# Eight-core chain of four blocks: start of the scan stage re-ordered, expert stage with gelu bias on ScalarE and part of the weighing on TensorE

### Which function is being tuned?

```python
# L0_attn: selective scan; INNER = 256 channels, 16 states
xc = conv1d_depthwise(x_s, conv_w, 4 taps, causal) + conv_b
x_s = silu(xc); dt = softplus(dt @ W_dt + b_dt); A = -exp(A_log)
h = exp(dt_t * A) * h + dt_t * b_t * u_t; y = sum_n h * c_t
out = layer_norm(residual + (y_plus_D_u * silu(z)) @ W_out)
# L0_ffn: tree of 8 levels of sigmoid gates, leaf_prob @ leaf_values, Wout
# L1_attn: 4 layers of
Yr = retention(layer_norm(X), 8 heads) + X
X = gelu(layer_norm(Yr) @ W1[i]) @ W2[i] + Yr
# L1_ffn: 8 experts, one chosen per token
gates = softmax(xf @ Wg + bg); idx = argmax(gates)
h = gelu(einsum('th,ehi->tei', xf, W1) + b1)   # exact gelu
y = einsum('tei,eih->teh', h, W2) + b2
out = y[token, idx]
# around each block: x = x + layernorm(block(layernorm(x)))
```

### What does the change do?

The small loads `wt` and `cb` are issued by ScalarE, the identity matrix is a transfer of its own, and the taps go ahead of `quarter` and `centre`. The product `Wk` of the taps and the input weights is made by VectorE in two parts instead of by GpSimd in one; the subtraction of the lost digits also moves to VectorE, and the removal of the mean from `X` to GpSimd. `dt` is projected before the B and C rows. The convolution has one bank for each half of the channels, with tanh, `U` and `Dtu` by halves; the spreading of the first B rows follows it. In the experts, ScalarE's gelu reads PSUM for one expert at a time with `b1` as its bias, and the lift on VectorE is gone. The products of experts 0 to 3 are weighed on ScalarE and summed with the bias row by matmuls with the identity; those of experts 4 to 7 are still weighed on VectorE. All tables of steps and both tables of fillers have new entries. The diff, cut:

```diff
-    (-3.01, 0.51, "y_out"), (-2.36, -2.09, "y_gate"), (-1.45, -0.90, "y_scale"), (-1.23, -0.70, "y_shift"),
-    (-0.90, 0.10, "y_square"), (-0.76, 0.09, "o_stats"), (0.11, 3.30, "o_norm"), (3.62, 4.63, "turn_b"),
-    (4.32, 4.63, "x_scan"), (5.55, 6.16, "routes"), (5.81, 5.98, "unit_b"), (6.12, 6.72, "splits"),
...
+    (-83.26, -59.45, "y_gate"), (-82.27, -49.06, "y_square"), (-60.05, -57.84, "y_out"), (-57.83, -46.75, "y_scale"),
+    (-48.20, -19.57, "y_shift"), (-20.40, -17.84, "o_stats"), (-17.24, -16.89, "o_norm"), (-17.18, -15.17, "turn_b"),
...
-    (1.02, 5.12, "square1"), (1.48, 6.94, "final"), (1.79, 8.26, "square_x"), (2.13, 9.99, "turn_x"),
-    (2.63, 8.48, "unit_x"), (3.59, 8.95, "exps"), (3.99, 10.03, "rows_x"), (4.37, 9.22, "shift"),
-    (4.54, 10.08, "logits"), (4.61, 10.17, "hidden0"), (4.70, 10.66, "lift0"), (6.26, 10.80, "choose"),
-    (6.26, 11.75, "hidden1"), (6.54, 11.92, "turn_c"), (7.06, 10.45, "gelu0"), (7.30, 10.66, "rows_c"),
-    (7.50, 13.31, "lift1"), (9.01, 14.04, "gelu1"), (9.18, 14.15, "pick0"), (9.28, 13.69, "down0"),
...
+    (6.58, 41.31, "turn_x"), (7.11, 15.24, "square1"), (7.28, 11.21, "final"), (7.94, 25.03, "square_x"),
+    (8.37, 43.37, "logits"), (9.39, 13.11, "unit_x"), (10.09, 42.43, "rows_x"), (10.70, 15.23, "shift"),
+    (10.88, 42.64, "choose"), (11.01, 43.79, "exps"), (14.18, 46.79, "hidden0"), (14.93, 45.45, "gelu0"),
+    (16.06, 82.90, "pick"), (18.60, 81.55, "gelu1"), (22.15, 47.95, "hidden1"), (23.40, 78.92, "down0"),
+    (24.08, 90.58, "down1"), (24.43, 83.20, "picked"), (37.98, 83.04, "rows_c"), (38.36, 82.99, "turn_c"),
...
+FOLD_STEPS = ((-45.02, 1), (-29.80, 2), (5.71, 3))
 
 
 FOLD_BANK = (4, 6, 7, 6)
 FILL = {
-    "start": 9, "a_norm": 1, "a_rows": 2, "skip": 8, "y_out": 1, "turn_b": 10, "routes": 0, "turn_l": 7, "load_r": 6,
+    "start": 9, "a_norm": 1, "skip": 4, "y_out": 1, "turn_b": 10, "routes": 0, "turn_l": 7, "load_r": 6,
     "keys": 0, "queries": 0, "out": 1, "up": 0, "down": 0, "turn1": 1, "turn_y": 2, "turn2": 1, "turn_x": 2, "gelus":
     0, "scan": 14}
 
 FILL_AT = {
-    ("turn_b", -1, 1): 1, ("leaf_sum", -1, 0): 2, ("leaf_sum", -1, 1): 2, ("load_r", -1, 0): 2,
-    ("load_r", -1, 1): 3, ("turn1", 0, 0): 2, ("keys", 0, 0): 2, ("turn_k", 0, 0): 2, ("scores", 0, 0): 2,
-    ("keys", 0, 1): 2, ("turn_y", 0, 1): 2, ("keys", 1, 1): 2}
+    ("turn_b", -1, 0): 2, ("turn_b", -1, 1): 1, ("leaf_sum", -1, 0): 2, ("leaf_sum", -1, 1): 2, ("turn1", 0, 0): 6,
+    ("keys", 0, 0): 2, ("turn_k", 0, 0): 1, ("scores", 0, 0): 1, ("turn_y", 0, 1): 2, ("turn2", 0, 1): 1,
+    ("turn_y", 1, 1): 2, ("turn2", 1, 1): 2, ("up", 1, 1): 1, ("turn_y", 2, 1): 2, ("turn2", 2, 1): 1,
+    ("turn_y", 3, 1): 2, ("turn2", 3, 1): 6}
...
             sync.dma_start(X[:, :, 0:D], x.rearrange("(t p) d -> p t d", p=P)).then_inc(x_in, 16)
+            sync.dma_start(Cs[:, CS["ident"]], const[:, CS["ident"]]).then_inc(ident_in, 16)
             first = slice(WA["x"].start, WA["dskip"].stop)
             sync.dma_start(Wa[:, first], wa[:, first]).then_inc(wx_in, 16)
-            sync.dma_start(Wt[0:RANK, :], wt).then_inc(wt_in, 16)
-            head, tail = slice(0, CS["centre"].stop), slice(CS["centre"].stop, CS_W)
-            sync.dma_start(Cs[:, head], const[:, head]).then_inc(ident_in, 16)
             sync.dma_start(Wa[:, WA["tap"]], wa[:, WA["tap"]]).then_inc(tap_in, 16)
-            sync.dma_start(Cb[0:1, :], cb).then_inc(cb_in, 16)
             sync.dma_start(Wa[:, WA["z"]], wa[:, WA["z"]]).then_inc(wz_in, 16)
+            head, tail = slice(CS["quarter"].start, CS["centre"].stop), slice(CS["centre"].stop, CS_W)
+            sync.dma_start(Cs[:, head], const[:, head]).then_inc(head_in, 16)
             sync.dma_start(Wb, wb).then_inc(wb_in, 16)
...
+            pool.wait_ge(head_in, 16)
             pool.wait_ge(wx_in, 16)
-            pool.wait_ge(tap_in, 16)
-            taps = "p (k c) -> p k c"
-            pool.tensor_tensor(Wk.rearrange(taps, k=TAPS), Wa[:, WA["x"]].unsqueeze(1).broadcast_to((P, TAPS, INNER)),
-                               Wa[:, WA["tap"]].rearrange(taps, k=TAPS), ALU.mult).then_inc(conv_w, 1)
-
-            for h in range(HALVES):
-                pool.wait_ge(hi_ready, h + 1)
-                pool.tensor_tensor(Hi[:, h, :], Ex[:, h, :], Hi[:, h, :], ALU.subtract).then_inc(rest_ready, 1)
-            pool.wait_ge(ident_in, 16)
             for h in range(HALVES):
                 pool.tensor_tensor(DiagD[:, tile(h)], quarter, Wa[:, WA["dskip"]][:, h:h + 1].broadcast_to((P, P)),
                                    ALU.mult).then_inc(d_diag, 1)
+
+            pool.wait_ge(a_normed, TILES)
+            for t in range(TILES):
+                pool.tensor_tensor(X[:, t, 0:D], X[:, t, 0:D], mv[:, t, 0:1].broadcast_to((P, D)), ALU.subtract).then_inc(d_diag, 1)
...
+            act.dma_start(Wt[0:RANK, :], wt).then_inc(wt_in, 16)
+            act.dma_start(Cb[0:1, :], cb).then_inc(cb_in, 16)
             act.preload_act_table_set("natural_log_exp_and_others")
             act.wait_ge(dt_w, 1)
-            act.copy(Wdt, bank[7][:, 0:INNER]).then_inc(dt_wc, 1)
+            act.copy(Wdt, bank[2][:, 0:INNER]).then_inc(dt_wc, 1)
...
+            for h in range(HALVES):
+                act.wait_ge(dt_done, h + 1)
+                act.activation(Ab[:, h, :], bank[2 + 4 * h][:, 0:S], ACT.Abs, bias=Wa[:, WA["b_dt"]][:, h:h + 1]).then_inc(abs_exp_ln, 1)
             act.wait_ge(bc_done, 1)
             act.copy(BCf[0:2 * NSTATE, :], bank[3][0:2 * NSTATE, 0:S]).then_inc(bc_kept, 1)
...
-            def tanh_of_u():
-                act.wait_ge(conv_done, 1)
-                act.activation(Th.rearrange("p h s -> p (h s)"), bank[4], ACT.Tanh, scale=0.5).then_inc(uz_tanh, 1)
+            for h in range(HALVES):
+                act.wait_ge(conv_done, h + 1)
+                act.activation(Th[:, h, :], bank[4 + 3 * h][:, 0:S], ACT.Tanh, scale=0.5).then_inc(uz_tanh, 1)
...
-                    act.wait_ge(h_lifted[t], part + 1)
-                    rows = Hid[:, t, part * BANK:(part + 1) * BANK]
-                    act.activation(rows, rows, ACT.Gelu).then_inc(h_ready[t], 1)
+                    for e in range(part * PART, (part + 1) * PART):
+                        act.wait_ge(hidden[t], e // 2 + 1)
+                        act.activation(Hid[:, t, tile(e)], up_home(t, e), ACT.Gelu,
+                                       bias=B1t[:, e:e + 1]).then_inc(h_ready[t], 1)
+                if what == "weigh":
+
+                    act.wait_ge(chosen, t + 1)
+                    act.wait_ge(expert_out[t], 1)
+                    for e in range(PART):
+                        act.activation(Weighed[:, t, tile(e)], R[t][:, tile(e)], ACT.Identity,
+                                       scale=oh[:, t, e:e + 1]).then_inc(weighed[t], 1)
...
+            dve.wait_ge(tap_in, 16)
+            taps = "p (k c) -> p k c"
+            for side in range(2):
+                pair = slice(2 * side * INNER, 2 * (side + 1) * INNER)
+                dve.tensor_tensor(Wk[:, pair].rearrange(taps, k=2), Wa[:, WA["x"]].unsqueeze(1).broadcast_to((P, 2, INNER)),
+                                  Wa[:, WA["tap"]][:, pair].rearrange(taps, k=2), ALU.mult).then_inc(conv_w, 1)
+
+            def positive_part(h):
                 dve.wait_ge(abs_exp_ln, h + 1)
-                own.put(dve.tensor_scalar(Dt[:, h, :], bank[2 + 4 * h][:, 0:S], Wa[:, WA["b_dt"]][:, h:h + 1], 0.0, ALU.add, ALU.max))
-            for h in range(HALVES):
+                dve.tensor_scalar(Dt[:, h, :], bank[2 + 4 * h][:, 0:S], Wa[:, WA["b_dt"]][:, h:h + 1], 0.0, ALU.add,
+                                  ALU.max).then_inc(dt_parts[h], 1)
+
+            def add_lost_digits(h):
+
                 dve.wait_ge(abs_exp_ln, HALVES + h + 1)
-                dve.tensor_scalar(Hi[:, h, :], Ex[:, h, :], 1.0, -1.0, ALU.add, ALU.add).then_inc(hi_ready, 1)
-            for t in range(TILES):
-                own.put(dve.tensor_scalar(X[:, t, 0:D], X[:, t, 0:D], mean0[:, t, 0:1], None, ALU.subtract))
-            for h in range(HALVES):
-                dve.wait_ge(rest_ready, h + 1)
-                own.put(dve.tensor_tensor(Dt[:, h, :], Dt[:, h, :], Hi[:, h, :], ALU.add))
-            own.settle()
+                dve.tensor_scalar(Hi[:, h, :], Ex[:, h, :], 1.0, -1.0, ALU.add, ALU.add).then_inc(dt_parts[h], 1)
+                dve.wait_ge(dt_parts[h], 2)
+                dve.tensor_tensor(Hi[:, h, :], Ex[:, h, :], Hi[:, h, :], ALU.subtract).then_inc(dt_parts[h], 1)
+                dve.wait_ge(dt_parts[h], 3)
+                dve.tensor_tensor(Dt[:, h, :], Dt[:, h, :], Hi[:, h, :], ALU.add).then_inc(dt_parts[h], 1)
+
+            for h in range(HALVES):
+                positive_part(h)
+            for h in range(HALVES):
+                add_lost_digits(h)
             for h in range(HALVES):
                 dve.wait_ge(abs_exp_ln, 2 * HALVES + h + 1)
+                dve.wait_ge(dt_parts[h], 4)
```

(112 more changed lines are left out.)

115 lines of the change are left out of this document (52 added, 63 removed), and 4 rows, old and new, of tables (EXPERT_STEPS, TREE_STEPS).

### What did one profiled run look like?

One profiled execution on the slowest core, in us unless ns is written; L12 is line 12 of the kernel. 1 busy time (PEld: TensorE's weight loads), 2 busy tenths in 40 slices (PEclk: granted clock), 3 DMA queues, 4 the chain that ended last, 5 costly groups with the idle time before them and its releaser, 6 DMA issues.

```text
span 164.8 us, 2800 instructions; the slowest of 8 cores (163.1 to 164.8 us)
## 1 busy us (share of the span) xinstructions
PE 146.6 (89%) x1015; PEld 92.8 (56%) x1015; DVE 90.9 (55%) x240; ACT 75.9 (46%) x237; POOL 72.2 (44%) x105
## 2 busy tenths in 40 slices
PE   7889999999989799999999999898989898889560
PEld 2368544435438265466666666575756665669450
DVE  2276799999945462254434352535325353368763
ACT  3382445556814574253447444455436354382300
POOL 3273068899953603334253353325152535443201
PEclk9986999999999999999999999999999999999755
DMA  4844999991000000000000000000000000000000
GB/s 92 230 146 116 370 259 283 342 336 64 0 2 0 0 4 0 0 0 0 4 0 0 4 0 0 4 4 0 4 0 0 4 0 0 0 0 4 0 16 16
DMA packets 3391, 9.49 MB, mean 58 GB/s; under 512 B 385, under 2 KB 1841, under 8 KB 3122
## 3 DMA queue, kind: packets, MB, share of 16 engines
q1 hardware_dynamic: 3378, 9.31, 18.4%
HBM read 9.15 MB, written 0.16 MB: 57 GB/s over the span
## 4 chain that ended last, share of the span: by engine, by line
PE 57%; POOL 13%; DVE 12%; ACT 7%; issue 4%; DMA 4%; SPq 1%; POOLq 0%; DVEq 0%
PE psum L901 53%; DMA Wa<-wa 4%; POOL Hc L418 4%; ACT Ht L555 3%; POOL hr L457 3%; PE psum L1015 3%; DVE Hs L711 2%; POOL rs L382 2%; POOL Wk L401 1%; DVE T L886 1%; ACT Ys L609 1%; ACT sq L473 1%; DVE Att L814 1%; POOL ex L463 1%; POOL DbuP L427 1%
## 5 line engine op out<-in xcount | busy, mean ns | idle before, releaser
L901 PE MATMUL psum<-idle 128*128 128x512 bf16 (+1 forms) x135 | 40.1, 389 | 1.7 <-DVE idle L656 1.0
L382 POOL TENSOR_TENSOR rs<-ss,mhalf 128x1 f32<-128x1 f32 x28 | 15.3, 549 | 32.0 <-ACT sq L473 31.9
L418 POOL TENSOR_TENSOR Hc<-Hs,Crow 128x512 f32<-128x512 f32 x15 | 18.8, 1268 | 9.9 <-DVE Hs L711 8.4
L901 PE MATMUL psum<-Ht,Wl 128*128 128x128 f32 x112 | 19.8, 300 | 2.0 <-ACT Ht L555 1.1
L457 POOL TENSOR_TENSOR hr<-hv,mhalf 128x8 f32<-128x8 f32 x8 | 13.2, 1647 | 17.5 <-DVE hv L819 17.5
L901 PEld LDWEIGHTS psum<-idle 128*128 128x128 bf16 x135 | 14.0, 106 | 11.5 <-issue 3.3
L511 ACT ACTIVATE psum<-Dt,Aneg 128x255 f32<-128x255 f32 x32 | 14.0, 469 | 12.6 <-DVE Hs L711 9.5
L901 PEld LDWEIGHTS psum<-Ht,Wl 128*128 128x128 f32 x112 | 14.6, 190 | 6.8 <-ACT Ht L555 5.5
L901 PE MATMUL psum<-Hc,Cs 128*128 128x512 f32 x32 | 17.0, 627 | 1.0 <-POOL Hc L418 0.9
L711 DVE TENSOR_TENSOR_SCAN Hs<-psum,Dbu 128x512 f32<-128x512 f32 x12 | 14.2, 1213 | 0.0
L555 ACT ACTIVATE Ht<-psum,Cs 128x128 f32<-128x128 f32 x16 | 7.3, 457 | 11.0 <-PE psum L1015 10.8
(11 more groups left out here) (197 smaller groups left out, 273.5 us busy)
## 6 DMA issues: line engine op xcount, KB each, us to landing
Wl<-wl SPq DMA_DIRECT2D x4, 705.0 KB, 16.8
Wd<-wd SPq DMA_DIRECT2D x1, 1092.0 KB
Crow<-bc_rows SPq DMA_DIRECT2D x1, 1024.0 KB, 10.7
Crow<-bc_rows SPq DMA_DIRECT2D x1, 768.0 KB, 7.6
Cs<-const SPq DMA_DIRECT2D x1, 679.0 KB, 13.4
Wa<-wa SPq DMA_DIRECT2D x1, 512.0 KB, 6.4
Bsb<-bc_rows SPq DMA_DIRECT2D x4, 128.0 KB, 6.6
Wb<-wb SPq DMA_DIRECT2D x1, 384.5 KB, 6.5
```

The costliest lines, as they stand in the source:

```text
L382: pool.tensor_tensor(rs[:, t:t + 1], ss[:, t:t + 1], mhalf[:, 0:1], ALU.pow).then_inc(done, 1)
L418: pool.tensor_tensor(Hc[n % 2], Hs[n % 3], Crow[:, n:n + 1, :].broadcast_to((P, HALVES, S)), ALU.mult).then_inc(hc_ready, 1)
L901: return pe.matmul(dst, weights, rows, start=start, stop=stop, skip_group_check=shared)
```

### What were the times without the change?

| | us |
|---|---|
| median of 3 runs (range) | 167.09 (166.88 to 167.31) |
| the profiled execution's own time | 166.57 |
| its span on the slowest core, core 0 | 164.8 |
| spans of the other cores | 163.1 to 164.0 |
| PE busy, of the span | 146.6 (89%) |
| DVE busy | 90.9 (55%) |
| ACT busy | 75.9 (46%) |
| POOL busy | 72.2 (44%) |

### What was expected?

Before the scans, the chain of waits ran through the taps' transfer, GpSimd's Wk, convolution, tanh, U, Dtu and first product. Sum: 167.1 - 3.2 (first scan) - 1.0 (experts) + 0.5 (layers) = 163.4 us, range 161.3 to 165.8.

### Faster or slower?

Faster: a run takes 2.6% less time than it did.

The changed kernel took 162.71 us in the median of 4 runs (162.61 to 162.97). The kernel before, with one more run beside it, has a median of 167.20 us. The ratio is 0.974 with a 95% interval of 0.9719 to 0.9761: the change made the kernel 2.6% faster. Comparisons leave disturbed executions out, so a ratio can differ from that of two medians. The profiled execution took 162.77 us, with a span of 161.0 us.

What follows compares the result with a forecast made beforehand.

Steps and rivals of the forecast that it cites:

- The expert step: Experts' end: gelu per expert feeds down products singly, VectorE loses lifts and bias copy, weighing runs beside; 1.0 us gained.
- The step on the first stage: Before the scans: Wk on VectorE lets the convolution begin near 9.3 us, first scan near 16.5; 3.2 us gained.
- The scans themselves don't change: Scans: same duration as before, with C rows sent about 1 us later but still there in time; no gain or loss.
- Orders and fillers: Layers: their new order of steps and extra fillers were priced at 0.5 us of loss.

### Why the time was forecast rightly and its parts were not

The prediction was 163.4 us, of 3.2 us from an earlier first scan, 1.0 us from the experts and 0.5 us lost in the layers, with the scans unchanged. Measured were 162.7 us. The total is close because two errors cancel, and that is luck: on the slowest core the start, scans included, gave nothing, and the last stage four times what was forecast.

**Main cause.** The time is that of the slowest core, and there the gain lies in the last stage. From the first normalized row of the experts' input to VectorE's last operation the slowest core went from 21.80 to 17.84 us, 3.96 us, while its whole gain was 3.81 us. Most of this is weighing taken off VectorE: with all eight products weighed there again, the changed kernel lost 3.0 us. Of the 3.96 us, 1.40 belong to the clock: on the six cores of the kernel before whose clock stayed up until 158 us this stretch took 20.40 us, on the slowest core, with a granted clock of 0.61 between 154 and 158 us, 21.80. The remaining 2.56 us are the new expert stage with its order. It is not all profit, since the new order reaches that stage later. With the new experts and their order put alone into the kernel before, the last layer's end took 1.16 us longer and the net gain was 1.40 us at equal clock. In the changed kernel the stage took 17.83 to 17.85 us on all eight cores, so none lost time to the clock there. That TensorE has more work in it (3.8 of each 4 us busy between 148 and 156 us on the slowest core, where the slowest core before had 2.60 of 4 us between 150 and 154 us, just ahead of the fall) fits this; no run here changed only that. Nor are the 1.40 us won by the expert stage alone. The new first stage put alone into the kernel before made it 1.4 us faster (165.16 us), and in its profiled execution too the slowest cores kept their clock and took 20.4 us for the old experts; the two cores whose clock fell early had started their scans early.

**The expert step was mis-sized.** The forecast took weighing on ScalarE and TensorE as something that runs beside VectorE and is worth little. With all eight products weighed on VectorE again the changed kernel took 165.70 us, 3.0 us more, and the stage 20.93 us instead of 17.84. VectorE is the queue of both tiles here. Four more weighings of 0.37 us for the first tile push back the second tile's choice and weighing, and its own four more come on top: 1.5 us and 1.6 us. Gelu with the bias in the activation and the new order, without the split weighing, left the stage no shorter than it had been at full clock (20.93 against 20.40 us).

**The step on the first stage failed on the cores that count.** It said that TensorE would begin the convolution near 9.3 us, take the 5.40 us of before and let the first scan start near 16.5 us. (The 5.40 us were those of a core whose granted clock was 0.68 there; at full rate the convolution takes 3.72 us.) On six cores the first scan did come at 15.54 to 17.13 us, with a convolution of 3.72 to 4.10 us, and the average over the eight went from 19.64 to 17.14 us. But on the slowest it came at 19.02, 0.7 us earlier than on the core that had been slowest before. Its convolution ended at 16.93 us, where it had ended at 16.87 us before. All of the 0.7 us lie behind it, where tanh, `U` and `Dtu` now go by halves. The forecast had read one core, where the projection of `dt` took 1.13 us, and took that rate for granted. On late cores of the changed kernel, which is to say those that still run at half rate, it takes 2.08 us, the four bias records ahead of it also 2.07 instead of 1.12, and the convolution begins at 12.5 to 12.8 us. In the kernel before, such half-rate work went unnoticed, because every core had some of it. Core 2 projected `dt` in 2.04 us, at a granted clock of 0.50 between 8 and 11 us, and began the convolution only at 13.11 us, but then took 3.72 us for it. Core 0 had projected fast and began at 11.47 us, after waiting for `Wk`, but its clock was at 0.50 within the convolution, which took 5.40 us. Both ended at 16.8 to 16.9 us, and the scans started at 19.67 and 19.71 us. With `Wk` early, four cores of the changed kernel have full rate through the whole first stage from 4.5 to 5.6 us on, and on the others the half-rate matmuls stand on the path. With the two fillers ahead of the transposes gone, the late cores' projection began 0.8 us earlier, but their first scans came only about 0.3 us earlier on average, as the clock rose no sooner, during the convolution.

**"The scans themselves don't change" was wrong on the same cores.** They took 27.17 us instead of 26.17. The forecast had looked at the C rows alone. Cutting their transfer in two left GpSimd's wait ahead of its third product at 1.6 us; before the change it had been 0.63 us. Taking the fillers ahead of TensorE's first sum from 14 to 8 brought this wait to 0.3 us, the late cores' scans to 25.7 to 25.9 us and the kernel to 161.65 us. TensorE came late out of the first stage and then worked through 3.22 us of fillers that others were waiting for.

**Orders and fillers.** The forecast was a loss of 0.5 us. The slowest core gained 0.50 us in the tree and lost 0.68 us in the layers with their later end, a balance of 0.18 us lost. (The 0.34 us that it gained between the scans and the tree belong to the first stage, whose change alone shows the same 3.41 against 3.75 us.) With the orders and fillers alone the tree and the layers together were 1.0 us shorter for the first tile, but the second tile came out of the layers 0.3 us later, 8.38 instead of 7.54 us behind the first. At full clock the old experts behind them therefore took 21.22 instead of 20.40 us, and this part alone was worth 0.2 us.

**What the parts sum to.** First stage, experts and orders, each alone, gave 0.9916, 0.9936 and 0.9960, which multiply to 0.981, against 0.974 together. Single parts still had cores whose clock fell in the experts, and the whole did not; that this is the difference is argued from the traces, not shown. Putting the old first stage back into the changed kernel gave times too far apart to use; the lowest was 0.7 us above the changed kernel.

### What carries over to other kernels?

Price a step on the slowest core, and look at the same row on all cores before the change: a duration of 1.13 us on one core and 2.04 on another is a warning once the wait that hides it is removed. An engine that serves two interleaved tiles is charged for both, so work taken off its queue can be worth twice what one tile's chain shows. Fillers placed against a wait turn into the wait when the work ahead of them moves; move or shorten them with it.

### What did the runs show of the hardware?

TensorE ran at half rate on some cores far into the kernel, although it was busy almost without a break from 0.99 us on: 12.5 of the 12.7 us up to 13.7 us on core 7 of the changed kernel. There two records of the projection of 32 columns, at 11.79 us, took 1.06 us, and 0.62 us on core 1; the filler at 6.09 us took 0.61 us and on core 1, at 5.39 us, 0.39. The trace's first record of the clock, at full rate (2.4 GHz), starts at 13.7 us on core 7, during the convolution that begins at 12.78 us, and at 4.5 us on core 1. The Trainium skill, "TensorE: Matmul & The Clock Gate", section "What's actually happening", says that the slow clock is the default state and that activity releases it; the traces agree that a core starts slow, and show that equal kernels on neighbouring cores can be released some 9 us apart. On cores 0 and 5 of the changed kernel the clock rose at 4.3 us but was back at 0.50 between 8 and 11 us, and that half rate stood on their path too.

A granted clock of 1.00 in a stretch of the view does not say that the clock was full, if the stretch lies ahead of the first record. The stretch from 5 to 13 us on core 7 of the changed kernel has the half-rate matmuls in it and no record, the one from 8 to 11 us on core 5 has a record (us, busy PE, PEld, DVE, ACT, POOL, granted clock, DMA, GB/s):

```profile
5.00:13.00 8.00, 7.77 (x18) 3.76 (x18) 2.81 (x9) 2.21 (x8) 2.14 (x5) 1.00 0.62 175
...
8.00:11.00 3.00, 3.00 (x7) 1.36 (x7) 2.23 (x4) 1.00 (x3) 1.01 (x3) 0.50 0.67 217
```

The projection of `dt` took 2.08 us in both. The same page of the Trainium skill, section "Seeing it yourself", warns that the trace events of the clock have been seen to be unreliable; these traces don't bear that out. On all cores of all ten profiled kernels a filler took 0.61 to 0.64 us ahead of the first record (731 fillers), 0.38 to 0.39 us within a record of full clock (9433), and 0.63 us within one of 0.50 (6). For the start of a kernel, compare the durations of equal matmuls, and take time without a record as half rate if they say so.
